# Moving the choice of tokens into another part of the round, and all stores of y rows onto one engine

## The diff under test

Masks, ranks and choice of tokens run in the dense part of the round before, at groups 12 to 20, and write to other PSUM banks. The helper tiles of the list lie contiguous in other memory, the one-hot matrices are compared from bf16 operands in pairs with ten rows each, three of them in a search step, and the value tiles are written in another order into the same place. The convolution begins at slot 4. The third store of y rows goes from behind the second to among the x loads, as the fourth and fifth were already. The first dense group stands ahead of the last turning of heads, and the projections come one group later.

```diff
-AR = 11
+AR = 10
-        mean, var, r, imp, s, t0, ... = [sb(n, [H, H]) for n in (...)]
+        moments = sb("moments", [H, 3, H])
+        mean, var, r = [moments[:, i, :] for i in range(3)]
         RHf = PG[:, :, 0:15].bitcast(BF16)
-        RH = RHf.rearrange("p h (j b) -> p h j b", b=6)
-        steps = PG[:, :, 16:20].bitcast(BF16).rearrange("p h m -> p m h")
-        bone = PG[:, :, 20:23].bitcast(BF16)
+        RH = RHf.rearrange("p h (j b) -> p j b h", b=6)
+        spare = ST[:, :, :].rearrange("p h s -> p (h s)")
+        steps = spare[:, 0:7 * H // 2].bitcast(BF16).rearrange("p (m h) -> p m h", m=7)
+        arb = spare[:, 7 * H // 2:4 * H].bitcast(BF16)
+        bone = moments[:, :, :].rearrange("p a h -> p (a h)").bitcast(BF16).rearrange("p (b h) -> p b h", b=6)
+        iota = sb("iota", [H, 128, 2], BF16)
-        aoh = [amem[...].bitcast(BF16).rearrange("p (a n) -> p a n", a=AR) for i in range(2)]
+        aoh = [amem[...].bitcast(BF16).rearrange("p (n a) -> p n a", a=AR) for i in range(2)]
+        ranked = [[PS[1 - which][0:H, i, 0:H + 1] for i in range(2)] for which in range(2)]
-        MASK_AT, ROOT_AT, EQ_AT, CHOOSE_AT, SEL_AT, RANK_AT, CONV_AT, SPLIT_AT = 3, 1, 5, 14, 17, 20, 5, 22
+        ROOT_AT, CONV_AT, ... = 1, 4, ...
+        MASK_AT, EQ_AT, CHOOSE_AT, SEL_AT, RANK_AT = 12, 14, 17, 18, 20     # now groups of the dense part
-        LIST_AT = {16 + 5 * i: 2 * i for i in range(NA // 2)}
+        LIST_AT = {17: (0, 3), 22: (3, 6), 27: (6, 9), 32: (9, NA)}
-        TURN1_AT, WO_AT, TURN2_AT, QK_AT, V_AT, TURN3_AT, H_AT, W2_AT, TURN4_AT, LG_AT = 0, 1, 3, 4, 6, 7, 9, 11, 19, 21
+        TURN1_AT, WO_AT, TURN2_AT, QK_AT, V_AT, TURN3_AT, H_AT, W2_AT, TURN4_AT, LG_AT = 1, 2, 4, 5, 7, 8, 10, 12, 20, 22
+        STORE_AT = {1: 2, 8: 3, 15: 4}
@@ sync engine @@
                 if kd is not None:
                     store_rows(kd, 0)
                     for b in range(5):
                         store_gate(kd, b)
                     store_rows(kd, 1)
-                    store_rows(kd, 2)
                 for g in range(XRING, GROUPS):
-                    if kd is not None and g == XRING + 8:
-                        store_rows(kd, 3)
-                    if kd is not None and g == XRING + 15:
-                        store_rows(kd, 4)
+                    if kd is not None and g - XRING in STORE_AT:
+                        store_rows(sp, "sp_held", kd, STORE_AT[g - XRING])
@@ vector engine @@
-                    link(v.scalar_tensor_tensor(ar[:, :], t0[:, :], -128.0, ar[:, :], ALU.mult, ALU.add))
+                    link(v.scalar_tensor_tensor(arb[:, :], t0[:, :], -128.0, ar[:, :], ALU.mult, ALU.add))
                 def list_values():
-                        step(v.tensor_tensor(RH[:, :, 2 + j, :], bone, bc(sp3[:, j, :], [H, H, 6], 2), ALU.mult))
+                        step(v.tensor_tensor(RH[:, 2 + j, :, :], bone[:, :, :], bc(sp3[:, j, :], [H, 6, H], 1), ALU.mult))
                 def one_hots(first, last):
-                        v.tensor_tensor(aoh[b % 2], bc(K[0:H, C_IOTA:C_IOTA + 128], [H, AR, 128], 1),
-                                        bc(ar[:, b * AR:(b + 1) * AR], [H, AR, 128], 2), ALU.is_equal
+                        v.tensor_tensor(aoh[b % 2].rearrange("p n (q a) -> p n q a", a=2), bc(iota[:, :, :], [H, 128, AR // 2, 2], 2),
+                                        bc(arb[:, b * AR:(b + 1) * AR].rearrange("p (q a) -> p q a", a=2), [H, 128, AR // 2, 2], 1),
+                                        ALU.is_equal
                                         ).then_inc(S["aoh_ready"], 1)
                 for n in range(48):
-                    if kl is not None and n == MASK_AT:
-                        masks()
-                    if kl is not None and n == SPLIT_AT:
-                        scale_parts()
-                    if kl is not None and n == CHOOSE_AT:
-                        choose()
-                    if kl is not None and n == RANK_AT:
-                        places()
...
-                        if 2 <= i < 2 + NA // 2:
-                            one_hots(2 * (i - 2), 2 * (i - 2) + 2)
-                        if i == 2 + NA // 2:
+                        if 2 <= i < 6:
+                            one_hots(3 * (i - 2), min(3 * (i - 2) + 3, NA))
+                        if i == 6:
                             read_list()
...
                 for g in range(GROUPS):
+                    if kd is not None and g == MASK_AT:
+                        masks()
+                    if kd is not None and g == CHOOSE_AT:
+                        choose()
+                    if kd is not None and g == RANK_AT:
+                        places()
+                        scale_parts()
                     if kl is not None and g == V_AT + 1:
+                        values()
                         split(0, QP)
                         split(1, KP)
-                        values()
@@ tensor engine @@
                 def ranks(which, mask, n):
-                    pe.wait_ge(S["mask_ready"], at(kl, 2, which))
-                    t.matmul(PD[0][0:H, 0:n], onesH, mask[:, 0:n], start=True, stop=True)
+                    pe.wait_ge(S["mask_ready"], at(kd, 3, which + 1))
+                    t.matmul(ranked[which][0][:, 0:n], onesH, mask[:, 0:n], start=True, stop=True)
-                if kd is not None:
-                    pe.wait_ge(S["xt_copied"], at(kd, GROUPS, GROUPS))
-                    pe.wait_ge(S["pg_copied"], at(kd, GROUPS, GROUPS))
...
-                    turn_heads(3)
...
+                    dense(0)
+                if ka is not None:
+                    turn_heads(3)
-                for g in range(GROUPS):
+                for g in range(1, GROUPS):
+                    if kd is not None and g == EQ_AT:
+                        ...
+                        ranks(0, eqx, H + 1)
+                    if kd is not None and g == SEL_AT:
+                        ...
+                        ranks(1, sel, H)
```

More of the change, by code:

```diff
@@ L176, in token_phase @@
         ST = sb("ST", [H, H, 6])
-        mean, var, r, imp, s, t0, t1, A1, Bn, gsc, gt, sel, ar = [
-            sb(n, [H, H]) for n in ("mean", "var", "r", "imp", "s", "t0", "t1", "A1", "Bn", "gsc", "gt", "sel", "ar")]
+        imp, s, t0, t1, A1, Bn, gsc, gt, sel, ar = [
+            sb(n, [H, H]) for n in ("imp", "s", "t0", "t1", "A1", "Bn", "gsc", "gt", "sel", "ar")]
+        moments = sb("moments", [H, 3, H])
+        mean, var, r = [moments[:, i, :] for i in range(3)]
         negt = sb("negt", [128, E])
@@ L198, in token_phase @@
         RHf = PG[:, :, 0:15].bitcast(BF16)
-        RH = RHf.rearrange("p h (j b) -> p h j b", b=6)
-        steps = PG[:, :, 16:20].bitcast(BF16).rearrange("p h m -> p m h")
-        bone = PG[:, :, 20:23].bitcast(BF16)
+        RH = RHf.rearrange("p h (j b) -> p j b h", b=6)
[4 more added lines that the diff above has]
+        iota = sb("iota", [H, 128, 2], BF16)
         amem = sb("amem", [128, 1536])
-        aoh = [amem[0:H, 768 * i:768 * i + 64 * AR].bitcast(BF16).rearrange("p (a n) -> p a n", a=AR) for i in range(2)]
+        aoh = [amem[0:H, 768 * i:768 * i + 64 * AR].bitcast(BF16).rearrange("p (n a) -> p n a", a=AR) for i in range(2)]
         HT = [amem[:, 768 * i:768 * (i + 1)].rearrange("p (a n) -> p a n", a=2) for i in range(2)]
@@ L293, in token_phase @@
         TAP_LIST = [(i, j) for i in TAP_ORDER for j in range(TAPS)]
-        MASK_AT, ROOT_AT, EQ_AT, CHOOSE_AT, SEL_AT, RANK_AT, CONV_AT, SPLIT_AT = 3, 1, 5, 14, 17, 20, 5, 22
-        IMP_AT, HALF_AT, FACTOR_AT, TURN_MAX_AT = 26, 28, 31, 2
+        ROOT_AT, CONV_AT, IMP_AT, HALF_AT, FACTOR_AT, TURN_MAX_AT = 1, 4, 26, 28, 31, 2
+        MASK_AT, EQ_AT, CHOOSE_AT, SEL_AT, RANK_AT = 12, 14, 17, 18, 20
         TAPS_IN_SLOT = 3
@@ L298, in token_phase, with store_rows @@
         SEARCH_AT = {3 + 5 * i: i for i in range(SEARCH)}
-        LIST_AT = {16 + 5 * i: 2 * i for i in range(NA // 2)}
+        LIST_AT = {17: (0, 3), 22: (3, 6), 27: (6, 9), 32: (9, NA)}
         ROWS_IN_EXP = 28
         REST = ROWS_IN_MAX + ROWS_IN_EXP
-        TURN1_AT, WO_AT, TURN2_AT, QK_AT, V_AT, TURN3_AT, H_AT, W2_AT, TURN4_AT, LG_AT = 0, 1, 3, 4, 6, 7, 9, 11, 19, 21
+        TURN1_AT, WO_AT, TURN2_AT, QK_AT, V_AT, TURN3_AT, H_AT, W2_AT, TURN4_AT, LG_AT = 1, 2, 4, 5, 7, 8, 10, 12, 20, 22
+        STORE_AT = {1: 2, 8: 3, 15: 4}
+        def store_rows(eng, held, k, b):
+            eng.wait_ge(S["y_rows"], at(k, 5, b + 1))
+            hold(eng, outer[held])
+            eng.dma_start(current[bass.ds((number(k) & 1) * NPIX + b * BR * H, BR * H), :].rearrange(
+                "(h w) c -> w h c", w=H), XT[:, b * BR:(b + 1) * BR, :]).then_inc(y_stored[b], 16)
         block = ctx.enter_context(nc.Block())
@@ L349, in copy_rows @@
                              ).then_inc(S["table_stored"], 16)
[L351 to L355, removed]
             def store_gate(k, b):
@@ L370, in one @@
                 if kd is not None:
```

(81 more changed lines are left out.)

## The computation

```python
def layer(x):                                  # x: 32 images, 128 channels, 110 x 110
    x = x + mixer(layernorm_channels(x))       # first half
    t = tokens(x)                              # (32, 12100, 128)
    return images(t + experts(layernorm(t)))   # second half: 64 experts, each takes 8 tokens of an image

def mixer(x):
    y = conv2d(x, conv_w, dilation=5, padding=15)        # 7 x 7, one output channel
    imp = sigmoid(gelu(batchnorm(y)))                    # one importance per pixel
    xs = x * imp
    _, idx = top_k(imp.reshape(B, -1), 768)
    idx = sort(idx)
    tok = take(xs, idx) + make_pos(H * H, C)[idx]
    q, k, v = split(tok @ w_qkv.T + b_qkv)               # 8 heads of 16
    o = softmax(q @ k.T / 4) @ v
    t1 = layernorm(tok + o @ w_o.T + b_o)
    t2 = layernorm(t1 + relu(t1 @ w1.T + b1) @ w2.T + b2)
    return xs with rows idx set to t2
```

## The kernel as it stood

| | |
|---|---|
| median of 3 runs | 10350.34 us (10343.32 to 10373.17) |
| profiled execution, its time | 10358.6 us |
| its span | 10357.0 us |
| PE / PEld busy | 7060.2 us (68%) / 4580.8 us (44%) |
| DVE (VectorE) busy | 6472.9 us (62%) |
| ACT (ScalarE) busy | 4960.0 us (48%) |
| POOL (GpSimd) busy | 2132.8 us (21%) |
| one round (dense part to dense part) | 4221 to 4465 us, 244 us |
| its stages | max about 75 us, exp about 82 us, dense about 87 us |

### One profiled run, no edit

How to read it: one execution, slowest core, us unless ns; L and a number is a source line. 1 busy time by engine, 2 the same in 40 slices (tenths; PEclk the granted TensorE clock), 3 DMA queues, 4 the chain that set the end, 5 groups by cost and what they waited for, 6 DMA issues and landing times. The chain is left out here.

```text
span 10357.0 us, 151378 instructions
## 1 busy us (share of the span) xinstructions
PE 7060.2 (68%) x44262; PEld 4580.8 (44%) x44262; DVE 6472.9 (62%) x14711; ACT 4960.0 (48%) x9025; POOL 2132.8 (21%) x2069
## 2 busy tenths in 40 slices
PE   4667767677677777777766777767777546666765
PEld 4344444444444444344444444444422435566665
DVE  5766666666666666766666666676675784233332
ACT  5445545445444454555544554545433883133333
POOL 2221112111221121111222112211211112222221
PEclk8777777777777777777777777777767775677775
DMA  5444444444444444444444444444431665488888
GB/s 153 118 107 108 108 112 115 113 114 113 123 111 105 105 110 109 115 107 105 105 112 105 108 109 115 112 119 110 117 92 22 215 204 171 154 313 310 311 315 312
DMA packets 1243728, 1472.33 MB, mean 142 GB/s; under 512 B 483227, under 2 KB 1044638, under 8 KB 1238710
## 3 DMA queue, kind: packets, MB, share of 16 engines
q1 hardware_dynamic: 1107894, 1057.52, 34.2%
q0 software_dynamic: 77360, 205.50, 9.1%
q10 hardware_dynamic: 57680, 199.59, 5.0%
HBM read 872.39 MB, written 793.38 MB: 161 GB/s over the span
## 5 line engine op out<-in xcount | busy, mean ns | idle before, releaser
L547 ACT ACTIVATE pmem<-pair 128x768 f32<-128x768 f32 x1536 | 1218.4, 811 | 967.4 <-PE pair L1089 545.5
L869 DVE TENSOR_REDUCE mx<-pair 128x1 f32<-128x768 f32 x1536 | 1417.0, 953 | 335.1 <-PE pair L1057 223.8
L499 ACT ACTIVATE XT<-XT,Bn,A 110x128 f32<-110x128 f32 x3520 | 1498.6, 489 | 124.0 <-issue 82.9
L1057 PE MATMUL pair<-kmem,qmem 96*128 96x384 bf16 x3072 | 1097.4, 456 | 616.3 <-DVE mx L869 485.8
L640 DVE BATCH_NORM_STATS2 ST<-XT 110x6 f32<-110x128 f32 x3520 | 751.7, 280 | 1041.3 <-ACT XT L482 1008.3
L950 PE MATMUL bank<-WGc,XR 128*110 128x113 f32 x7040 | 1247.6, 281 | 0.0
L949 PE MATMUL bank<-K,XR 128*110 128x128 f32 x3520 | 1061.5, 302 | 260.4 <-DMA XR<-in_x 213.9
L950 PEld LDWEIGHTS bank<-WGc,XR 128*110 128x110 f32 x7040 | 1152.3, 199 | 12.9 <-issue 12.9
L482 ACT ACTIVATE XT<-bank 110x512 f32<-110x512 f32 (+1 forms) x896 | 529.4, 591 | 1088.1 <-PE bank L950 1084.6
L1649 ACT ACTIVATE OT<-bank 128x440 f32<-128x440 f32 x704 | 506.8, 768 | 1003.9 <-PE bank L1761 733.3
L1089 PE MATMUL pair<-qmem,kmem 99*128 99x384 bf16 x3072 | 850.5, 383 | 150.9 <-issue 86.5
(11 more groups left out here) (277 smaller groups left out, 11441.7 us busy)
## 6 DMA issues: line engine op xcount, KB each, us to landing
current<-XT SPq DMA_DIRECT2D x160, 1210.0 KB
table<-current SPq DMA_DIRECT2D x32, 6050.0 KB, 22.2
FT<-table SPq DMA_DIRECT2D x352, 550.0 KB
out<-OT ACTq DMA_DIRECT2D x352, 550.0 KB
XR<-in_x SPq DMA_DIRECT2D x864, 220.0 KB, 3.7
GR<-glog SPq DMA_DIRECT2D x384, 256.0 KB, 6.6
glog<-PG SPq DMA_DIRECT2D x160, 605.0 KB
parts<-pmem POOLq DMA_DIRECT2D x64, 576.0 KB, 7.6
```

Of the source, the lines that this page charges most:

```text
L499: ins = a_.activation(XT[:, h, :], XT[:, h, :], ACT.Identity, bias=Bn[:, h:h + 1], scale=A1[:, h:h + 1])
L547: a_.activation(PR[n % 4][:, :, :], halves(PS[n % 2]), ACT.Exp).then_inc(S["exp_done"], 1)
L869: v.tensor_reduce(mx[:, n:n + 1], halves(PS[n % 2]), AX.XY, ALU.max).then_inc(S["max_read"], 1)
L1057: ins = t.matmul(PS[n % 2][:, a, 0:HALF], QS[0:KROWS, h, q * 128:(q + 1) * 128], KS[0:KROWS, h, a * HALF:(a + 1) * HALF], start=True, stop ...
```

## Timing with the edit

Change in run time: +3.6%.

The changed kernel takes 10732.35 us (median of 8 runs, 10714.76 to 10740.42) against 10353.05 us of the kernel before: a ratio of 1.0362, 95% interval 1.035 to 1.0373. It is slower by 380 us. 176 us faster was forecast.

A forecast was written before the change was run, and what follows sets the result against it. The kernel was taken as bound round by round, some 32 rounds at 244 us. Savings of 7.5 us (max stage) and 3 us (exp), less 5 us (dense), gave 5.5 us a round, 176 us in all: 10175 us, range 10010 to 10350.

The forecast's parts named there:

- some 13 us come back: Exp stage: five value writes in strided order, one of 660 elements taking 3.2 us, add some 13 us, early, where TensorE waits.
- I count 3 us saved: Exp stage: cheaper steps and one-hots against dearer strided value writes were said to save 3 us a round.
- 5 us and 8 us saved: Exp stage: about 5 us from steps written contiguously, about 8 us from one-hots if bf16 pairs run at twice the rate.
- 2 us were forecast for the two: Exp and dense stages: 3 us saved in the exp stage, 5 us lost in the dense part, each round.
- its way to the slower side: Third count 8 us later net, exp stage loses 5 us, dense 8 us; round 5.5 us longer, 10525 us; slower 0.13.
- 7.5 us saved: Max stage: some 9 us of masks, choice, places and split leave VectorE's chain; conv slots hold part back, 7.5 us saved.
- 5 us lost: Dense part: some 6 us more VectorE work, TensorE waits for the choice at group 18; 5 us lost a round.
- counted as nil: Moved third store: less traffic beside the gathers, more among the x loads, no net effect.
- 32 was used: Whole kernel: some 32 rounds at 244 us, by which the 5.5 us saved a round was multiplied.

## Review

### Why the prediction was wrong

**The main cause.** While the threshold search runs in the exp stage, VectorE also writes five value tiles, between the second and the third of its nine counts. The change turned the order of these writes, so that neighbours in time lie 452 bytes apart, and they took 14.5 us a round instead of 3.6. In the unchanged kernel this order alone, with everything else as before, made 10356 us into 10766 us (ratio 1.0397, 1.038 to 1.0414); in the changed kernel, writing row by row again brought 10732 us down to 10452 us. TensorE, in its program order, can't go on with scores and weights until it has summed the next count: it stood for 12.16 us behind the writes, and ScalarE's exponentials with it.

Where the time goes shows in the distance from the beginning of the exp stage to TensorE's first matmul of a count (us, means over 15 or 16 rounds):

| | 3rd count | 4th | 6th | 9th | end of stage |
|---|---|---|---|---|---|
| before | 19.3 | 28.0 | 40.1 | 56.6 | 82.5 |
| before, value writes along the stride | 30.2 | 40.7 | 52.4 | 69.8 | 96.3 |
| changed | 25.3 | 38.5 | 58.9 | 76.8 | 103.9 |
| changed, value writes row by row | 17.1 | 30.5 | 50.5 | 68.5 | 95.4 |
| changed, that and two one-hots in a step | 17.1 | 29.3 | 42.0 | 61.6 | 88.6 |

The write order costs 10.9 us at the third count in the unchanged kernel, all that the writes grew by. In the changed kernel it costs 8.2 us there (25.3 against 17.1), and 8.5 us at the end of the stage. From the third count to the sixth the changed kernel takes 33.6 us where 20.8 were enough before; that is the second cause, told below.

**The step that failed.** The prediction took 4.9 ns an element from another strided write and said that some 13 us come back; measured were 10.9 us more, so the duration was priced well. The step that failed is the one behind it, "I count 3 us saved" in the exp stage. Its own terms, 5 us and 8 us saved and 13 us lost, add up to nothing and not to 3 us; and though it said that the loss falls early, where TensorE waits, it put no price on that and set savings against costs along VectorE's chain as though only its total length mattered. The exp stage with the dense part lost 15.5 us a round, where 2 us were forecast for the two. Of the savings only that of the steps (3.79 to 0.95 us) comes ahead of the third count and softens it, from 10.9 to 6.0 us; that of the one-hots (1.62 to 0.82 us each) comes too late for it. The prediction had this as its way to the slower side, with a net delay of 8 us at the third count, near the 6.0 us measured; but it let the exp stage lose 5 us in all, where 21.4 us were lost, since it had neither of the next two points.

**What it missed: three one-hots on two buffers.** Three in a step mean that the third waits until TensorE has used the first, and TensorE does so four slots after the count. Such waits, of 5.1 to 5.4 us, came to 16 us a round, in the steps before the fourth, fifth and sixth counts. With the list matmuls three slots earlier they were 6 us a round and the kernel 10538 us; with two in a step on top of the row-wise writes it took 10224 us, 228 us less than with these alone. The one-hots' own saving, 8 us a round by the prediction and 7 us measured (ten of 1.62 us before, eleven of 0.82 us after), was thus turned into 16 us of waiting.

**What it missed: the clock.** In the middle 36 us of the exp stage the granted clock was 0.91 in the mean before and 0.59 after. Eight of TensorE's matmuls with the values took 1.51 us at 0.50 (1.2 GHz) in place of 0.85 us at 1.00 (2.4 GHz). Windows around the 12 us standstill of TensorE, from 4330.9 to 4343.1 us, in the changed kernel:

```profile
4335.00:4343.00 8.00, 0.00 (x0) 0.00 (x0) 7.59 (x9) 0.00 (x0) 0.00 (x0) 0.50 0.41 114
4343.00:4348.40 5.40, 5.33 (x24) 1.34 (x24) 1.48 (x3) 2.64 (x5) 0.00 (x0) 0.50 0.00 0
4348.60:4351.80 3.20, 2.86 (x38) 2.21 (x40) 1.22 (x4) 1.57 (x4) 0.00 (x0) 1.00 0.00 0
4352.00:4362.00 10.00, 7.16 (x33) 2.14 (x29) 4.12 (x7) 4.30 (x8) 0.00 (x0) 0.50 0.00 0
```

The Trainium skill, TensorE: Matmul & The Clock Gate, section What's actually happening, calls the throttled state the default, which activity releases. This case's trace agrees, with 0.50 late in the standstill and 1.00 only once TensorE was at work again. But the standstill is not what keeps the clock low: it fell again between 4351.8 and 4352.0 us, right behind 30 matmuls of the list and before TensorE's next wait for a count began, at 4353.5 us. With row-wise writes and no 12 us wait it was still 0.64, and 0.85 with two one-hots in a step; the unchanged kernel with the strided writes had the 12 us wait and 0.75. So the low clock goes with the steps of three one-hots more than with the writes. That it makes up the difference between the waits and the time lost (10.9 us more of writing and 13.8 us more of exp stage, in the unchanged kernel with the strided writes) is argued; no run held the clock apart from the waits and from the slower list matmuls.

**The max stage.** 7.5 us saved was forecast, for masks, choice and places taken out; 2.2 us was measured (71.2 to 69.0). VectorE's work did go: 58.5 us busy in a window of 71 us before, 50.7 us in one of 69 us after. But its waits for TensorE before the maxima grew from 107.6 to 192.7 us in 4000 us, which are 16.3 rounds before and 15.4 after: from 6.6 to 12.5 us a round. The prediction allowed 1.5 us for the slots that carry convolution. Maxima start some 1.4 us apart there, each 0.96 us long, so TensorE sets the pace, and removing VectorE's work from them gives little; no run held this apart. TensorE also began this stage with an idle time of 6.9 us a round where it had 3.9 before (105.7 and 63.8 us in 4000 us), for which the profile names no engine. Those 3.0 us are more than half of the 5.3 us missing, and their cause stays open.

**The dense part.** 5 us lost was forecast for choice and places between the groups. TensorE waited for the choice 2.2 us a round (34.0 us in 4000 us), and for the last normalization 1.6 us where it had been 2.5. The masks took 0.32 and 0.27 us there, and 1.65 and 1.58 us in the max stage, where GpSimd was scaling the maps at the same time; whether that is the reason no run shows. With the value writes and one-hot waits mended, exp and dense together were 174.1 us against 174.7. The steps and the one-hots are some 12 us of VectorE's work a round cheaper in it and the value writes 3 us dearer, so the moved work and the rest may cost something that these savings hide; no run took the move back alone. With the 2.4 us of the max stage the mended kernel, at 10224 us, is 1.3% faster than before. How the 174.1 us divide between dearer list matmuls, one group moved ahead, and the moved work stays open.

**The store.** The third store of y rows moved to among the x loads; SyncE issued all of them before as well. It was counted as nil, and it is: with the third store put back the kernel took 10735.55 us, ratio 1.0352 against 1.0362.

**The number of rounds.** 32 was used; 29 rounds have all stages, which is a small error: 13.3 us by 29 gives 386 us, where 380 were measured.

### What to carry to other kernels

Where another engine waits at several points along a chain, don't add savings and costs over the chain: put each at the point that waits next, in order of time. When a tile is laid out anew, look at every operation that writes or reads it; here it paid to walk so that the side which is written has the neighbours inside. Work that needs more buffers than there are can turn its own saving into a wait. Look at the granted clock too: TensorE can be busy for as long as before and get through a third less.

### What the runs showed of the hardware

- VectorE writing 660 bf16 elements from two sources at a stride of 452 bytes took 3.2 to 3.6 us, with six neighbours of 2 bytes inside 0.78 us; reading with 220 bytes between neighbours and writing six together, 1.33 to 1.40 us. From one source it was 1.80, 0.39 and 0.86 us. That is about 4.9 ns an element for the strided write, 2.0 ns for the strided read and 1.2 ns with neither. The strided write took the same 3.2 to 3.6 us whether the source was contiguous or itself read at 452 bytes. A read at 452 bytes with a contiguous write was not measured, so the two strides differ in this comparison. The Trainium skill, SBUF — State Buffer, section Door 1: The DMA port swizzle, says that each access that crosses to another 16-byte line pays a penalty; the runs agree that both strides cost, and add that the write at 452 bytes cost more than the read at 220.
- A one-hot comparison with both operands in bf16 and pairs inside took 0.82 us for 1280 elements, 0.64 ns each; with f32 operands 1.62 us for 1408, 1.15 ns each. The Trainium skill, VectorE: DVE Perf Modes, section What auto-detection actually checks, gives 16-bit tensors with a step of one as the condition of a doubled rate; the trace agrees, with 1.8.
- Matmuls whose weights are read 20 bytes apart came at 65 ns each, contiguous ones at 33 ns (1.30 us for 20, 0.72 us for 22); their weight loads had medians of 157 and 96 ns. The two come from different kernels; no run changed this alone.
- A store of 1.2 MB between x loads or ahead of them made no difference, 10732 and 10736 us.
